# A graph kernel's edge stage: loops written out, and the scalar sums moved ahead of the softmax divisor

## Time and profile before

| What | Value |
| --- | --- |
| median of 3 runs | 2086.26 us (2082.03 to 2088.21) |
| the profiled execution's own time | 2087.82 us |
| its span in the trace | 2085.8 us |
| first to last radial product of the edge stage (start) | 156.2 to 827.1 us |
| whole span: TensorE, VectorE, ScalarE, GpSimd busy | 79%, 74%, 52%, 56% |
| 405 to 424.5 us, three blocks inside the loop: the same four | 19.22, 19.29, 17.48, 16.04 us of 19.5 us |

### The profile page before, as it was taken

One profiled execution on the slowest core, in us unless ns is written; L12 is line 12 of the kernel. 1 busy time (PEld: TensorE's weight loads), 2 busy tenths in 40 slices (PEclk: granted clock), 3 DMA queues, 4 the chain that ended last, 5 costly groups with the idle time before them and its releaser, 6 DMA issues. The chain is left out here.

```text
span 2085.8 us, 37260 instructions
## 1 busy us (share of the span) xinstructions
PE 1649.0 (79%) x8640; PEld 1333.6 (64%) x8641; DVE 1548.4 (74%) x3887; ACT 1091.0 (52%) x3875; POOL 1165.7 (56%) x1226
## 2 busy tenths in 40 slices
PE   1678999999999999676768788888777774439997
PEld 0466787787878788553446566666565653439996
DVE  4636888999999898774358999999999986522222
ACT  0137888888988898241035444444444424414443
POOL 0018888787887787001047776766777721534444
PEclk9557999999999999887889999999999995569999
DMA  2035555555555554073966655666656644337884
GB/s 91 31 120 156 150 157 153 152 160 157 157 158 155 152 161 133 1 228 117 323 190 199 187 172 170 178 179 178 178 170 175 175 134 139 113 115 208 214 211 121
DMA packets 141817, 329.51 MB, mean 158 GB/s; under 512 B 20811, under 2 KB 61804, under 8 KB 141510
## 3 DMA queue, kind: packets, MB, share of 16 engines
q0 software_dynamic: 80624, 246.10, 41.9%
q1 hardware_dynamic: 59894, 81.29, 12.6%
q10 hardware_dynamic: 1120, 0.23, 0.1%
HBM read 267.62 MB, written 61.00 MB: 158 GB/s over the span
## 5 line engine op out<-in xcount | busy, mean ns | idle before, releaser
L1298 POOL DMA_INDIRECT att_G<-vq,k_src_s x424 | 451.4, 1065 | 199.4 <-issue 114.0
L673 POOL DMA_INDIRECT edges_G<-tab,k_src_i x400 | 402.6, 1007 | 242.8 <-SPq L656 131.5
L1466 PE MATMUL att_ps_a<-att_G,k_X 128*128 128x264 f32 x848 | 231.7, 420 | 74.7 <-DVE att_G L1373 74.7
L804 PE MATMUL edges_ps_a<-edges_ring,edges_hot 128*128 x848 | 255.6, 383 | 2.2 <-DVE edges_hot L617 2.2
L1466 PEld LDWEIGHTS att_ps_a<-att_G,k_X 128*128 128x128 f32 x848 | 162.7, 201 | 119.9 <-DVE att_G L1373 92.5
L1427 PE MATMUL att_ps_k<-l_K,att_hotT 128*128 x848 | 210.6, 392 | 23.8 <-DVE att_G L1315 14.7
L805 PE MATMUL edges_ps_a<-edges_ring,edges_hot 128*128 x848 | 207.1, 326 | 0.0
L750 DVE TENSOR_TENSOR l_acc<-l_acc,edges_ps_a 128x256 f32 x424 | 174.7, 412 | 40.2 <-PE edges_ps_a L805 34.4
L1502 ACT ACTIVATE att_hotT<-att_ps_t 128x512 f32<-128x512 f32 x106 | 63.3, 597 | 265.3 <-PE att_ps_t L1419 265.3
L1382 DVE TENSOR_TENSOR l_acc<-l_acc,att_ps_a 128x264 f32 x424 | 177.6, 419 | 20.3 <-DVE l_acc L1382 12.5
L1427 PEld LDWEIGHTS att_ps_k<-l_K,att_hotT 128*128 128x128 f32 x848 | 156.5, 195 | 51.8 <-issue 33.8
(11 more groups left out here) (364 smaller groups left out, 3672.3 us busy)
## 6 DMA issues: line engine op xcount, KB each, us to landing
l_acc<-in_W SPq DMA_DIRECT2D x56, 512.0 KB, 4.0
xg<-l_acc POOLq DMA_DIRECT2D x5, 3354.0 KB, 33.3
xg<-l_acc SPq DMA_DIRECT2D x3, 3354.0 KB, 24.3
l_acc<-xg SPq DMA_DIRECT2D x56, 129.0 KB, 3.8
att_G<-vq,k_src_s POOLq DMA_INDIRECT x424, 3.7
tab<-nodes_row SPq DMA_DIRECT2D x25, 256.0 KB, 2.0
edges_G<-tab,k_src_i POOLq DMA_INDIRECT x400, 3.6
vq<-qkv_row SPq DMA_DIRECT2D x25, 256.0 KB, 7.4
```

The lines of the kernel that those rows point to most:

```text
L673: e.indirect_dma_start(out=G[:, b, j, :], out_offset=None, in_=d["tab0"], in_offset=bass.IndirectOffsetOnAxis(ap=cols(k["src_i"], g * GT + ...
L804: e.matmul(ps_a[j][:, 0:D], hot[:, b % 2, j, :], cols(flat, slot, D), start=True, stop=False)
L1298: e.indirect_dma_start(out=G[:, (g % NB) * GT + j, :], out_offset=None, in_=d["vq"], in_offset=bass.IndirectOffsetOnAxis(ap=k["src_s"][:, ...
L1466: e.matmul(ps_a[s % 4][:, 0:A], hot[:, g % 12, j, :], G[:, (g % NB) * GT + j, 0:A], start=True, stop=True).then_inc(sum_ps, 1)
```

```diff
@@ VectorE, one block
                         single(0)
+                        scalar_sum(g, b)
+                        single(1)
                         divisor(g)
-                        single(1)
                         weights(g, b)
-                        scalar_sum(g, b)
                         turned(g, b)
                         if not (last and b == UN - 1):
                             largest(g + 1)
@@ VectorE, the blocks; TensorE and ScalarE alike
-                body(0)
-                with e.Fori(1, NI - 1) as it:
-                    body(it)
-                body(NI - 1, last=True)
+                for it in range(NI):
+                    body(it, last=it == NI - 1)
```

## The result

The kernel after takes 2096.03 us (median of 6 runs, 2092.93 to 2098.46), the kernel before 2086.62 us (median of 6 runs, 2082.03 to 2088.21): ratio 1.0045, 95% interval 1.0032 to 1.0059. It is slower by some 9.4 us. The profiled execution's span grew from 2085.8 to 2095.2 us.

The account below looks back on a forecast made before the run. A ring through ScalarE, TensorE and VectorE was taken to set the pace; steady blocks 0.4 to 0.5 us longer, less about 22 us of loop ends, net 10 to 25 us, taken as 12: 2098 us, range 2072 to 2120.

Parts of the forecast that it names:

- The ring's sum: Before the divisor: +1.1 us for sums and second add, -0.61 us stall, perhaps -0.1 us; block 6.85 to 7.0 us.
- the ring: In the loop, waits through ScalarE, TensorE and VectorE set the pace: 6.48 us a block before the change.
- The loop ends: Blocks 10 to 90: loop ends make 6.76 us of a steady 6.48 us; removing them saves about 22 us.
- The prediction's other term: In the loop's 80 blocks, the steady block was to become 0.4 to 0.5 us longer.
- The other side: GpSimd's gathers alone pace blocks near 6.5 us, some 0.25 us saved on 97 blocks: 2062 us; chance faster 0.29.
- The collision that the prediction named: VectorE's divisor runs into GpSimd's work in the loop: 0.77 us, against 0.16 us in unrolled blocks.

## Why the prediction was right

**The main cause.** The kernel became 0.45% slower (2096.03 against 2086.62 us) because the four scalar sums and the second add now stand in a ring of waits that closes once a block: ScalarE's copy of the transposes, TensorE's hidden product and first aggregation, VectorE's first add, the divisor and its reciprocal, ScalarE's weights and vector messages, and the next copy. The block went from 6.48 us in the steady loop to 6.84 us. The new order alone, with the loops kept, took 2112.7 us (ratio 1.0144, interval 1.0127 to 1.0161). Writing the loops out alone took 2083.57 us (ratio 1.0005, interval 0.9988 to 1.0022), no change that can be told; on top of the new order it gave back 16.7 us. Without that the loss would have been some 26 us (2112.7 against 2086.62 us) and not 9.4 us.

**The ring's sum, right term by term.** The prediction put 1.1 us ahead of the divisor, took 0.61 us away for a divisor that no longer stalls, and gave back some 0.1 us for an earlier first add: 6.85 to 7.0 us a block, and the measured block, 6.84 us, is just below the lower end. In the traces, from the copy to the weights: the way from the copy to the first add went from 2.78 to 2.65 us (-0.13), from the add's start to the divisor's from 0.33 to 1.43 us (+1.10), from the divisor to the weights from 1.02 to 0.41 us (-0.61). That is +0.36 us, and 6.84 us a block. All of it shows in one wait: ScalarE's idle time for the reciprocal, 0.67 us before and 1.03 us after. With the second add put back behind the divisor the sum holds too: the block without a stall was 6.51 us, 0.33 us less, and 74 of 80 blocks were that plus the divisor's stall, to 0.03 us.

**Where the ring was put too widely.** The prediction had the ring set the pace inside the loop of the kernel before. There only 33 of 80 blocks stood at 6.50 us, those with a stalled divisor, and in such a block the first add stood right behind VectorE's own radial product, 0.07 us later than TensorE's aggregation would have let it start. Without the stall that ring would need some 5.87 us, an estimate (6.48 - 0.61), less than GpSimd's 6.42 us with no gather drawn out, and 18 more blocks, whose divisors did not stall, alternated between 6.42 and 6.90 us.

**That the ring holds the block, and not GpSimd, is shown.** In the steady block of the kernel after GpSimd has no idle time either, with two gathers of a block drawn out to 1.08 and 1.23 us, so it could have been the one. With one gather in four left out it waited 1.7 us in a block and the block stayed at 6.84 us (2092.75 us, one run). The same gather left out in the old order, also written out, took the block to 6.12 us and the kernel to 2023.72 us (one run). That GpSimd, faster by itself, runs up against VectorE until its gathers are drawn out to the same block time is a reading of the rows, and not shown.

**The loop ends, mis-sized, and some luck.** The prediction put the 0.28 us between the mean block of the loop (6.76 us) and its steady block (6.48 us) down to loop ends, 22 us over 80 blocks. With the new order the loop ends were worth 16.7 us. With the old order they were worth nothing that can be measured: blocks 10 to 90 took 541.2 us written out and 540.9 us with loops. The stalls at the loop ends had gone (18.1 us of VectorE's time in the trace before), but now 42 of the 80 blocks, for 18 before, were pairs of 6.42 and 6.90 us, in which GpSimd's gathers are drawn out beside VectorE's work, and three blocks took some 10 us behind standstills of GpSimd. Why the looped code settled more often at 6.50 us is not shown. The prediction's other term was too large as well: the steady block was to gain 0.4 to 0.5 us, and over the 80 blocks the new order alone cost 24.6 us (565.5 against 540.9 us), 0.31 us a block, of which writing the loops out gave back 16.3 us, 0.20 us a block. Both were less than forecast, the two errors partly cancelled, and so 2098 us came closer to 2096.03 us than its terms did to theirs.

**The other side, too hopeful.** The strongest way to a faster kernel had the ring covered, GpSimd alone setting the pace near 6.5 us, and 2062 us. It asked for a ring shorter than GpSimd's 6.42 us, and the ring, with no stall in it, was 6.84 us.

**The collision that the prediction named is there, but not beside every gather.** VectorE's divisor reads two small tiles, 4 elements a partition, and took 0.15 us undisturbed and up to 0.78 us. In the kernel with only the sums moved, one that started 0.39 us into the last gather of a block ended 0.16 us after that gather; blocks with that stall took 7.06 us and blocks without it 6.51 us. In that kernel, the kernel before and the one with the loops written out alone, 89 of the 97 divisors that started in the last of a block's four gathers stalled, and none of the 67 that started in one of the first three; the others that stalled were beside GpSimd's two sums. Why the last gather, which has the sums behind it, differs from the first three is not shown. The Trainium skill, page "SBUF — State Buffer", section "Who interferes with whom", says that a VectorE instruction with two inputs in SBUF contends with a GpSimd instruction that reads SBUF, and that the order of issue decides which of them waits. Beside the sums, which read SBUF, the trace agrees: divisors of 0.50 and 0.35 us ended within 0.02 us of the second sum's end. In the steady block the new order places the divisor between GpSimd's second sum and its first gather, and so does take the stall away. It pays 1.10 us for 0.61 us.

The loop ends' stall itself (2.2 to 3.2 us before seven radial products in the kernel before) has no releaser in the profile. The Trainium skill, page "Runtime: NRT & Kernel Launch", section "Instruction fetch mechanics", says that a taken branch to code outside the window held breaks the sequential prefetch and waits for a fetch; the trace agrees so far as the stalls stand at the loop ends alone (18.1 us at seven of them) and are gone in the written-out kernel. What was fetched is not shown, and GpSimd, whose code has no loop here, stands 1.77 us three times as well.

## What to carry to other kernels

Before an instruction is moved ahead of another to dodge a stall, follow the result that it delays around to where it comes back: an engine with idle time of its own can still be in the ring that sets the block, and there 1.1 us of work costs more than 0.6 us of stall. Removing stalls such as loop ends pays only on what sets the pace: writing the loops out was worth 16.7 us in one order and nothing that could be measured in the other. Where two limits stand close together, here GpSimd's 6.42 us a block and a ring of 6.5 to 6.8 us, cut one of them in both versions and see which version moves.

## What was not expected of the hardware

GpSimd and VectorE slow each other down in both directions, and the two engines settle into patterns. For a gather it matters what VectorE is doing when the gather starts. In the kernel after, from 230 to 790 us, 143 gathers started while one of VectorE's three large operations with both inputs in SBUF was running (one-hot matrices, scalar parts of the messages, radial products), and 115 of them took 1.01 to 1.33 us; the other 183 took 0.94 to 0.96 us, all of them, also where such an operation began inside the gather. A divisor of 4 elements a partition takes 0.15 us, or up to 0.78 us beside GpSimd's sums and the last gather ahead of them. With the same instructions every time, the kernel with only the sums moved had blocks of 6.51 us in one stretch and 7.05 us in another, and its runs spread over 23 us (2091.12 to 2114.02), where the six of the kernel after lay within 5.5 us.
